# Four edge passes of a graph network: TensorE fetches two of eight chunks, and the one-hots for it are made two groups ahead

**Profiler page.** The page is one execution under the profiler, slowest core; times in us unless marked ns, Lnnn a source line. Parts: engine busy times, 40 slices in busy tenths (PEclk is TensorE's granted clock), DMA queues, the critical chain, the costliest instruction groups (busy, mean ns, idle before and its releaser), DMA issues. The chain is left out here.

```text
span 11102.9 us, 148127 instructions
## 1 busy us (share of the span) xinstructions
PE 6214.9 (56%) x32887; PEld 4553.4 (41%) x32888; DVE 5872.5 (53%) x8499; ACT 1852.2 (17%) x6814; POOL 5979.5 (54%) x6263
## 2 busy tenths in 40 slices
PE   2777766676666655655276455527743333733327
PEld 1666555455445542322165222316622222622227
DVE  6444321244444447888798788888921113611128
ACT  0222344300000001000165100006600000000000
POOL 2777677577767744777100377720017773067760
PEclk8666777767766666667655677655555555855559
DMA  2333444444444435898298498938813333333333
GB/s 60 89 87 85 101 122 121 100 122 122 123 103 123 123 79 177 291 291 292 74 385 310 139 292 292 292 101 354 343 57 81 82 82 73 93 86 81 82 73 107
DMA packets 849239, 1689.91 MB, mean 152 GB/s; under 512 B 393492, under 2 KB 463141, under 8 KB 795256
## 3 DMA queue, kind: packets, MB, share of 16 engines
q1 hardware_dynamic: 443488, 1089.62, 28.4%
q0 software_dynamic: 227424, 434.31, 17.5%
q10 hardware_dynamic: 178256, 165.14, 4.7%
HBM read 1244.70 MB, written 445.40 MB: 152 GB/s over the span
## 5 line engine op out<-in xcount | busy, mean ns | idle before, releaser
L553 POOL DMA_INDIRECT gathered_rows<-node_table,index x2912 | 2821.6, 969 | 1172.7 <-issue 870.2
L573 PE MATMUL ps_sum<-messages,onehots 128*125 128x65 f32 (+3 forms) x13312 | 2216.7, 339 | 766.2 <-ACT messages L811 465.2
L553 POOL DMA_INDIRECT gathered_rows<-rel_table,index x1664 | 1569.8, 943 | 1911.0 <-ACT index L543 1404.6
L573 PEld LDWEIGHTS ps_sum<-messages,onehots 128*125 128x125 f32 x13312 | 2144.8, 254 | 887.1 <-issue 867.1
L553 POOL DMA_INDIRECT gathered_rows<-xl_table,index x1664 | 1573.6, 946 | 1660.1 <-PEq L1440 1153.8
L704 PE MATMUL ps_G<-table_parts,low_onehots 125*128 125x320 bf16 x6240 | 1520.5, 426 | 596.1 <-DVE low_onehots L715 581.1
L1454 PE MATMUL ps_Z<-xr_parts,onehots_turned 125*128 x4992 | 1211.5, 414 | 945.1 <-DVE z L1485 896.9
L1571 PE MATMUL ps_Q<-query_parts,onehots_turned 125*128 x4992 | 655.4, 206 | 1478.6 <-DMA onehots_turned<-onehots_turned 1472.6
L725 DVE TENSOR_TENSOR rows_by_feature<-ps_G,fifth_onehots 128x320 f32<-128x320 f32 x416 | 204.6, 492 | 2074.1 <-PE ps_G L704 2069.9
L704 PEld LDWEIGHTS ps_G<-table_parts,low_onehots 125*128 125x128 bf16 x6240 | 818.7, 136 | 1169.0 <-issue 585.4
L1454 PEld LDWEIGHTS ps_Z<-xr_parts,onehots_turned 125*128 125x128 bf16 x4992 | 618.5, 124 | 1538.8 <-issue 1191.6
(11 more groups left out here) (310 smaller groups left out, 5551.8 us busy)
## 6 DMA issues: line engine op xcount, KB each, us to landing
stash_a<-gathered_rows SPq DMA_DIRECT2D x208, 1300.0 KB
kept_rows<-stash_a SPq DMA_DIRECT2D x208, 1300.0 KB
onehots<-onehots_kept SPq DMA_DIRECT2D x520, 500.0 KB
onehots_turned<-onehots_turned SPq DMA_DIRECT2D x416, 250.0 KB
stash_r<-gathered_rows ACTq DMA_DIRECT2D x208, 272.0 KB
kept_rows<-stash_r SPq DMA_DIRECT2D x208, 272.0 KB
onehots_kept<-onehots ACTq DMA_DIRECT2D x104, 500.0 KB
gathered_rows<-node_table,index POOLq DMA_INDIRECT x2912
```

Of the source, the lines that this page charges most:

```text
L553: pool.indirect_dma_start(G[:, HALF * k + q, 0:width], None, table, bass.IndirectOffsetOnAxis(IDX[:, k, q:q + 1], 0)).then_inc(gathered[k] ...
L573: return nc.tensor.matmul(ps_sum[0:BN, bass.ds(at, width)], S[:, j, :], M, start=False, stop=True, skip_group_check=True)
```

**Starting point.**

| what | value |
|---|---|
| median of 3 runs | 11110.41 us (11110.4 to 11113.78) |
| the profiled execution's own time | 11104.71 us |
| its span in the profile | 11102.9 us |
| mean granted TensorE clock over the span | 0.638 of full speed |
| busy over the span | TensorE matmul 6214.9 us, VectorE 5872.5 us, GpSimd 5979.5 us, ScalarE 1852.2 us |
| gathers of the first four passes (L553, from node_table) | 2912, busy 2821.6 us |
| fetch matmuls (L704) | 6240, busy 1520.5 us |

**Reference program.**

```python
# L0, twice
msg = h[src] * edge_weight[:, None]
h_neigh = jax.ops.segment_sum(msg, dst, num_segments=n) * inv_deg
h = h @ W_self[l].T + h_neigh @ W_neigh[l].T + b_neigh[l]
# L1, twice
a0 = a_mu0 + jnp.exp(a_ls0) * eps0        # eps0 = edge_attr_64
h = h * norm_out
m = h[src] * a
agg = jax.ops.segment_sum(m, dst, num_segments=n_nodes)
return agg * norm_in @ W + b
```

**Patch.** The constant `FETCH` goes from 1 to 2: TensorE fetches the rows of the last two chunks of each group, and GpSimd gathers six instead of seven. The loads of `low_rows`, the one-hots and the picking grow to two chunks with it. `pick_rows` is cut in two: its first part, the one-hots, becomes `make_low_onehots`, which is called two groups ahead, in front of the picking of the next group's rows.

```diff
--- before.py
+++ after.py
@@ -37,7 +37,7 @@
 NG = NS // HALF
 MROWS = E // C + 2
 PER = 7
-FETCH = 1
+FETCH = 2
 FIVE = 5
 BANK = 512
 R = 8
@@ -706,10 +706,9 @@
                                                 start=a == 0 and part == 0, stop=a == FIVE - 1 and part == 2)
                 last.then_inc(bank_made.sem, 1)
 
-        def pick_rows(dve, LR, OT, HI, ids, BR, ps_G, G, i, k):
+        def make_low_onehots(dve, LR, OT, HI, ids, i, k):
 
             i, k = i + k // K, k % K
-            n = K * i + k
             v = nc.vector
             dve.wait_ge(low_loaded[k].sem, low_loaded[k].at(16 * i + 16))
             v.tensor_tensor(OT[0:BN, k, :, :, :], LR[0:BN, k, :].rearrange("p (g e) -> p g e", e=P).unsqueeze(2).to_broadcast([BN, FETCH, FIVE, P]),
@@ -717,6 +716,12 @@
             v.tensor_tensor(HI[:, k, :, :], pos[:, 0:FIVE].unsqueeze(1).to_broadcast([P, FETCH, FIVE]),
                             fifth_all[:, bass.ds(i * U + HALF * k + HALF - FETCH, FETCH)].unsqueeze(2).to_broadcast([P, FETCH, FIVE]),
                             ALU.is_equal).then_inc(high_made.sem, 1)
+
+        def pick_rows(dve, HI, BR, ps_G, G, i, k):
+
+            i, k = i + k // K, k % K
+            n = K * i + k
+            v = nc.vector
             chunks_free(dve, i, k)
             dve.wait_ge(high_made.sem, high_made.at(n + 1))
             for g in range(FETCH):
@@ -820,7 +825,9 @@
                         v.memset(M[:, :, D:D + 1], 1.0).then_inc(ready, 1)
                         make_ids(ids)
                         split_table(HP, rest[:, :, :, :])
-                        pick_rows(dve, LR, OT, HI, ids, BR, ps_G, G, 0, 0)
+                        for k in range(2):
+                            make_low_onehots(dve, LR, OT, HI, ids, 0, k)
+                        pick_rows(dve, HI, BR, ps_G, G, 0, 0)
 
                         def turn(i, last_turn):
                             for k in range(K):
@@ -832,8 +839,10 @@
                                                         pos[:, 0:w].unsqueeze(1).to_broadcast([P, HALF, w]),
                                                         field[:, bass.ds(i * U + HALF * k, HALF)].unsqueeze(2).to_broadcast([P, HALF, w]), ALU.is_equal)
                                     make_onehots(S, i, k).then_inc(onehot_made.sem, 1)
+                                if not (last_turn and k >= K - 2):
+                                    make_low_onehots(dve, LR, OT, HI, ids, i, k + 2)
                                 if not (last_turn and k == K - 1):
-                                    pick_rows(dve, LR, OT, HI, ids, BR, ps_G, G, i, k + 1)
+                                    pick_rows(dve, HI, BR, ps_G, G, i, k + 1)
 
                         with dve.Fori(0, TURNS - 1) as i:
                             turn(i, False)
```

**Estimate beforehand.** GpSimd's gathers were taken to pace the four passes: 4 x 104 x 1.25 = 520 us saved, less a fifth for low-clock stretches, leaves 420 us, so 10690 us, range 10560 to 10900.

**Outcome.** Faster: a run takes 4.7% less time than it did.

The changed kernel takes **10582.82 us** (median of 8 runs, 10577.27 to 10587.11) against 11109.13 us for the kernel before on the same chip: a ratio of **0.9526**, 95% interval 0.9516 to 0.9537. The span of the profiled execution went from 11102.9 to 10582.1 us, 521 us shorter, and 519 us of that lie in the four passes.

| pass | before, us | after, us | saved, us | saved for each of 104 groups, us |
|---|---|---|---|---|
| one (also counts, builds one-hots) | 977.5 | 850.0 | 127.5 | 1.23 |
| two (also turns the one-hots) | 919.1 | 789.1 | 130.0 | 1.25 |
| three | 917.0 | 786.2 | 130.8 | 1.26 |
| four | 917.2 | 786.4 | 130.8 | 1.26 |
| sum | 3730.8 | 3211.7 | 519.1 | |

The account below looks back on a forecast made before the run.

Parts of the forecast that it names:

- The pacer: In the four passes GpSimd's gathers set the pace, 1.25 us each; one fewer per group saves 520 us.
- its row: In pass one, before the change, a group was read as taking 9.25 us.
- The clock: In the four passes TensorE idles less with two fetches, so its granted clock rises from 0.66 to 0.76 to about 0.9.
- The step that was mis-sized: In the four passes, a fifth off the 520 us for low-clock stretches where TensorE falls behind, leaving 420 us saved.
- VectorE's added work: In each group, another one-hot, product and reduction, about 1.8 us; VectorE, busy only 2 to 4.3 us, has room.
- The early one-hots: With low one-hots made early, TensorE's fetch no longer follows VectorE's work on the group before; no separate size given.
- The strongest rival: Clock stays 0.66 to 0.76, TensorE paces the passes, about 0.85 us a group slower: 11460 us; slower given 0.12.

**Why the prediction was right, and where it was 107 us short.**

The forecast was 10690 us, faster; the kernel took 10582.8 us, inside the range of 10560 to 10900.

- **The pacer.** The prediction said that GpSimd's gathers set the pace of the four passes, 1.25 us each, and that one gather less in each of 416 groups is worth at most 520 us. That GpSimd issues one gather less in each group is the main cause of the outcome, and it is shown: the four passes became 519 us shorter, 1.23 to 1.26 us a group, and with everything else of the change kept but the seventh gather still issued (into a tile that nobody reads) the kernel took 11114.5 us, level with the 11114.7 us of the kernel before beside it. For pass one the prediction misread its row: it gave a group 9.25 us, from a window that ends 15 us before the pass does. The whole pass is 9.40 us a group, and its mean gather with the gap 1.32 us, not 1.25.
- **The clock.** It said that TensorE, with two fetches, would be granted about 0.9 in place of 0.66 to 0.76, since it would idle less. The passes show 0.91 to 0.97. Thirty fetch matmuls take 4.24 us in stretches at the full clock, and TensorE is busy 6.6 us of a group of 7.6 in pass three. That a second fetch would not fit at the old clock is the prediction's estimate (9.4 to 10.5 us of TensorE in a group); no run held the clock down. What raised the clock is the added work itself: in two kernels that both issue seven gathers a group and both make the one-hots early, at a pace of 8.8 us a group, pass three was granted 0.67 with one fetch and 0.84 with two. With the pace at 7.6 us as well it was 0.91. The Trainium skill, page "TensorE: Matmul & The Clock Gate", section "Part 1: The HAM clock gate", says that the slow clock is the default and that activity releases it; these passes agree, 0.67 to 0.84 by a second fetch alone. The Trainium skill, same page, section "Wait — 56ns, not 53.3ns?", gives the start-to-start time of warm back-to-back matmuls as the columns over 2.4 GHz plus about 2.5 ns, by which 320 columns would take an estimated 136 ns; the trace agrees, as thirty take 4.24 us and fifteen 2.20, 136 ns for each one more.
- **The step that was mis-sized.** The prediction took a fifth off the 520 us, 100 us, for stretches at the low clock in which TensorE would fall behind. TensorE does still spend stretches at the low clock, but GpSimd did not notice: of its idle time only 0.9 to 4.9 us a pass are put down to TensorE's sums, and none of these waits is longer than the ordinary gap of 0.3 us. So that term measured about zero in place of 100 us. TensorE's mean busy time (6.6 to 7.1 us of a group) stayed under GpSimd's 7.5 us, and a gather has only to wait for the sums of the group four earlier. That this depth is what absorbs the slow stretches follows from the code and was not varied in a run. VectorE's added work, put at 1.8 us a group, measured 1.5 to 1.7 us and fitted as foreseen.
- **The early one-hots.** The prediction gave them one clause: that the fetch no longer follows VectorE's work on the group before. They carry more than that. Without them the two fetches made the kernel 5% slower, 11667.7 us: in passes three and four messages, one-hots, fetch, picking and again messages form a chain through VectorE and TensorE, 10.6 us in a group of pass four (11.0 in that pass's mean), and GpSimd waited 3.4 us for it in that group. Pass one has a like chain, with VectorE's other one-hots in the place of the messages (11.1 us in a group). And alone, with one fetch, they were worth nothing (11106.8 us, ratio 0.9994): TensorE's 278 us of waiting for one-hots in pass three turned into 225 us of waiting for messages and 45 us more of busy time, at a clock of 0.67 instead of 0.69. Neither half of the change is faster; together they save 4.7%.
- **The strongest rival** was a clock that stays at 0.66 to 0.76, with TensorE as the pacer and 11460 us. It did not come. A kernel slower than before did exist close by, with the two fetches alone, but TensorE was not its pacer: it was the chain through VectorE, at a clock of 0.80 in pass one and 0.81 in passes three and four. Low stretches had a part in it (1.5 of the 10.6 us in the group of pass four, where the fetch took 5.75 us in place of 4.24), but without them that group would still be an estimated 9.1 us, against 8.8 before.

**What to carry to other kernels.**

Count what the pacing engine issues and price one item with the gap behind it; the gain of taking one away is that price times the count, as long as the engine that takes over the work stays under the new pace. Judge that engine at the clock it will have when it is fuller, not at the clock of the idle profile, and look for a stretch of the same trace in which it is full. A large wait in the groups (here the 581 us for which TensorE's matmuls waited for one-hots before the change) is worth nothing while its engine is not the pacer, but it can become the chain that sets the pace as soon as more work is put behind it: move the producer early in the same change.

**What the runs showed of the hardware.**

- More work shortened the time of each piece: with a second fetch the mean fetch matmul fell from 426 to 317 ns, and twice the fetches raised TensorE's fetch time by 27% only (1520.5 to 1929.6 us). At an unchanged pace, with the one-hots early in both kernels, it fell from 434 to 339 ns in pass three.
- Moving TensorE's wait from the fetch to the sums did not raise the clock, though the wait became shorter: 0.69 with 278 us of waiting for one-hots, 0.67 with 225 us of waiting for messages (pass three).
- GpSimd's gather kept its 0.94 to 0.95 us in passes two to four of every kernel, and its gap of 0.30 us wherever it did not wait for sums, with TensorE and VectorE at very different loads. In pass one the mean gather was 1.02 us before and 1.04 us after; what lengthens it there stays open.
